# Taking 40 blank products out of TensorE's stream in a gated two-layer attention kernel

## The chip, the cores and the metric

The kernel runs on all 8 cores of one Trainium2 chip; each core computes one batch element, and the cores exchange nothing. The metric is the device time of the slowest core, in microseconds, so one core that is late sets the result.

## The reference, cut to what matters

```python
x = x + tanh(g_xattn[0]) * L0_xattn(layernorm(x), ctx, ctx)     # 16 heads of 8, causal, softmax
x = x + tanh(g_ffn[0])   * L0_ffn(layernorm(x), w8, w8_scale, b) # row-quantised to fp8, one 128x128 product
x = x + tanh(g_xattn[1]) * L1_xattn(layernorm(x), ctx, wq, wk, wv, wo, rel_bias)  # bias by distance
x = x + tanh(g_ffn[1])   * L1_ffn(layernorm(x), wg, w1, w3)      # 8 experts, gates of the top 2
```

Per core x and ctx are 256 tokens by 128 features.

## The kernel before

The 256 tokens are two blocks (c = 0, 1) of 128. For each layer and block the queries and keys are split into bf16 parts (high, middle, low) and turned by TensorE (`kT`, `qT`, lines 989 and 999). A first product of the scores, `F` (lines 1015 to 1028), only serves the row maxima `M`, which VectorE reduces (line 803). The maxima are turned (`T`, line 1038), the second product `G` (lines 1048 and 1051) gives the scores less the maxima, ScalarE exponentiates them (`E`, line 501), GpSimd or VectorE masks or weights them (`W`), and TensorE multiplies by the values (`V`, line 1070) and turns the heads back (`OT`, line 1079). `qzT` and `ff` are the turn and the product of the fp8 layer, `x2T` and `q1p` lead to the queries of layer 1, `aT`, `x3T`, `h1`, `h3`, `lg` belong to the output projection and the experts.

Every engine runs its own queue in order. The order of all steps is written out by hand in one list, `TOKENS`; each engine takes from it the steps that are its own and waits on counting semaphores. A token such as `qT.1.0.0+11` names the step and, behind the plus, a number of blank products. `take` is called at the head of each TensorE step: it waits until the step's PSUM bank has been emptied, then issues that number of products of a tile of zeros, 128x128 by 128x256 in bf16, into the bank that the step will overwrite. The waits for the step's own operands come behind it:

```python
for sem, k in freed.get(BANK[item], ()):
    pe.wait_ge(sem, k)
freed[BANK[item]] = emptied
for _ in range(BLANKS.get(item, 0)):
    mm(bank(*item)[:, 0:S], blank[:, 0:P], blank[:, 0:S], start=True, stop=True)
```

Ahead of the list stand eight more blank products, 128x512 each, which need only the tile of zeros (line 1191, `WARM = 8`). In the rows the names are the buffers: pS holds `F`, pE holds `G`, pC most of the turns and small products, pO the values' products; qA and qB are turned queries, kS turned keys, qx the split queries with their maxima.

Of the kernel before, what the change touches and what calls it, by code (L numbers as in the profile page):

```python
# [35 lines left out]
W = NT * S - P  # L36
# [9 lines left out]

TOKENS = """
q0stat.0.0 k0hi.0 q0stat.0.1 k0rest.0 q0d.0 q0stat.0.2@pool k0mid.0 pow.0.0 q0stat.1.0 q0stat.1.1 k0low.0@pool k0dup.0
qhi.0.0@act qrest.0.0 q0stat.1.2@pool kT.0.0.1+2 qdup.0.0 k0hi.1 k0dup.1 qmid.0.0 q0d.1 kT.0.0.0 qlow.0.0 kc.0.0.1.1
k0rest.1 caus kc.0.0.0.0 rmax pow.0.1 qT.0.0.1+5 tabT qT.0.0.0 kc.0.0.1.0@dve qc.0.0.1 k1p F.0.0.2 kc.0.0.0.1@dve  # L50
qhi.0.1 k0mid.1 k0low.1 qrest.0.1 qc.0.0.0@act M.0.0.2 fv qdup.0.1 tabtr tab kT.0.1.1 kc.0.1.1.0@dve qmid.0.1@act
qlow.0.1@pool F.0.0.3 M.0.0.3 fc kT.0.1.0 kc.0.1.0.1@dve T.0.0.2 kc.0.1.1.1 kc.0.1.0.0 F.0.0.0 qT.0.1.0 M.0.0.0
F.0.0.1 M.0.0.1 T.0.0.3 B.0.0.2 G.0.0.2 qT.0.1.1 qc.0.1.0@act F.0.1.1 M.0.1.1 T.0.0.0 B.0.0.3 G.0.0.3 E.0.0.2 T.0.0.1
# [5 lines left out]
k1low.0@pool kT.1.0.0 kc.1.0.0.0 x1s.0.1 M.0.1.6 T.0.1.3 W.0.1.0 G.0.1.4 kc.1.0.0.1 E.0.1.4 W.0.1.1 V.0.1.0 W.0.1.3  # L59
xd.0.0@pool wqp wqc W.0.1.2 xd.0.1 xd.0.2 V.0.1.1 OC.0.1.0 xd.0.3 fp8.0.0 B.0.1.3@dve G.0.1.7 E.0.1.7 fp8.0.1 fp8.0.2  # L60
dec.3 fp8.0.3 dec.4 fp8.0.4 dec.5 x1b.0@dve qzT.0 G.0.1.6 dec.6 E.0.1.6 qzc.0@dve x1s.0.2@pool pow.1.0 xsw.0 W.0.1.5
W.0.1.4 ff.0+3 x2.0 x2s.0.0 OT.0.1.0 W.0.1.7 W.0.1.6 V.0.1.2 x2T.0 x2s.0.1 x2s.0.2 k1mid.1@act V.0.1.3 x2c.0 q1p.0
pow.2.0 AT.0.1.0.0 AT.0.1.0.1 OC.0.1.1 qhi.1.0@act qrest.1.0 OT.0.1.1+2 qdup.1.0 k1low.1@pool kT.1.1.0 AT.0.1.1.0
AT.0.1.1.1 x1.1 x1s.1.0 x1s.1.1 xd.1.0 xd.1.1 xd.1.2 qmid.1.0@act qlow.1.0@pool qT.1.0.0+11 xd.1.3 fp8.1.0
x1s.1.2@pool pow.1.1 kc.1.1.0.0 fp8.1.1 qT.1.0.1 kc.1.1.0.1 qc.1.0.0@act kT.1.0.1 kc.1.0.1.1 F.1.0.3+5 kc.1.0.1.0
qc.1.0.1@act fp8.1.2 M.1.0.3 kT.1.1.1 fp8.1.3@pool fp8.1.4@pool kc.1.1.1.0 F.1.0.2 F.1.0.1 kc.1.1.1.1 M.1.0.2 xsw.1
qzT.1+2 F.1.0.0 T.1.0.1 M.1.0.1 qzc.1 M.1.0.0 B.1.0.1 ff.1+2 F.1.0.7 G.1.0.2 E.1.0.2 x1b.1 F.1.0.5 x2.1 x2s.1.0
x2T.1+1 x2s.1.1 x2c.1 T.1.0.0 B.1.0.0 woT x2s.1.2 pow.2.1 woTg q1p.1 qhi.1.1@act M.1.0.7 qdup.1.1 v1p v1c G.1.0.0
F.1.0.4 E.1.0.0 M.1.0.5 G.1.0.3 E.1.0.3 qrest.1.1 qmid.1.1 qlow.1.1 W.1.0.2 F.1.0.6 qT.1.1.0 qc.1.1.0@act wogp wogc
M.1.0.4 T.1.0.2+1 B.1.0.2 M.1.0.6 G.1.0.1 W.1.0.0 E.1.0.1 W.1.0.3@dve F.1.1.0+2 T.1.0.3 M.1.1.0 B.1.0.3 F.1.1.1  # L70
G.1.0.4 G.1.0.5 F.1.1.2 qT.1.1.1 E.1.0.4 E.1.0.5 qc.1.1.1@act G.1.0.6 M.1.1.1 T.1.1.0 W.1.0.1 F.1.1.3 V.1.0.0 M.1.1.2
E.1.0.6 B.1.1.0@dve G.1.1.0 F.1.1.7 G.1.0.7 E.1.1.0 W.1.0.4 M.1.1.3 M.1.1.7 F.1.1.6 E.1.0.7 V.1.0.1 T.1.1.1 G.1.1.1
M.1.1.6 W.1.0.7@dve F.1.1.5 W.1.0.5 T.1.1.3 OC.1.0.0 V.1.0.2 W.1.0.6 OT.1.0.0 V.1.0.3 B.1.1.1@dve G.1.1.2 F.1.1.4
B.1.1.3@dve AT.1.0.0.0 E.1.1.1 W.1.1.1 OC.1.0.1 W.1.1.0 E.1.1.2 M.1.1.5 G.1.1.3 E.1.1.3 OT.1.0.1 AT.1.0.0.1 G.1.1.6
M.1.1.4 AT.1.0.1.0 AT.1.0.1.1 E.1.1.6 T.1.1.2 G.1.1.7 aT.0 aTc.0 V.1.1.0 x3T.0 B.1.1.2@dve wog x3p.0 W.1.1.6@dve
E.1.1.7 G.1.1.4 W.1.1.2 G.1.1.5 E.1.1.5 x3c.0@dve h1.0.0 W.1.1.3 V.1.1.1 h1.0.1 x3.0 x3s.0.0 E.1.1.4 OC.1.1.0 x3s.0.1
x3s.0.2@pool W.1.1.5@dve pow.3.0 W.1.1.4@dve V.1.1.2 th.0.0 W.1.1.7 V.1.1.3 lg.0 th.0.1 OC.1.1.1 si.0.0 OT.1.1.0
si.0.1 OT.1.1.1 lgs.0.0 AT.1.1.0.0 rank.0.1 AT.1.1.0.1 h3.0.0 AT.1.1.1.0 AT.1.1.1.1 aT.1 aTc.1 x3T.1+4 rank.0.0 ev.0.0
rs3.0.0 x3p.1 lgs.0.1 rank.0.2 h3.0.1 rank.0.3 x3c.1 lg.1 x3.1 h1.1.0 x3s.1.0 nmr.0 ge.0 gk.0 x3s.1.1 gsum.0.0 x3s.1.2
gsum.0.1 ev.0.1 gm.0.0@act rs3.0.1 h1.1.1 rs3.0.2 pow.3.1 th.1.0 rs3.1.0 lgs.1.0 lgs.1.1 nmr.1 ge.1 rank.1.0 rank.1.1  # L80
rank.1.2 rank.1.3 gsum.0.2 th.1.1 rs3.1.1 gk.1 dg.1.0 dg.1.1 h3.1.0 si.1.0 ev.1.0 si.1.1 h3.1.1 ev.1.1 gm.0.1 s1.0
s2.0@dve gsum.1.0 rs3.1.2 s3.0@dve gsum.1.1 gsum.1.2 acc.1.0 acc.1.1 y.0 y.1
""".split()


def parse(token):
# [14 lines left out]
    pow="pool", x1b="pool", rs3="pool", nmr="pool", fv="pool", fc="pool", consts="pool", W="pool",  # L101
    caus="pool", gm="pool", s1="pool", s2="pool", s3="pool",
    k0dup="act", k0mid="act", qdup="act", tabT="act", tab="act", dist="act", k1c="act", k1hi="act", v0="act",
    gates="act", wqc="act", woTg="act", wogc="act", wog="act", v1c="act", E="act", qzc="act", x2c="act", aTc="act", x3c="act",
    ge="act", th="act", dg="act", kc="act", B="act", OC="act",
    tabtr="pe", distp="pe", k1p="pe", kT="pe", qT="pe", wqp="pe", woT="pe", wogp="pe", v1p="pe", F="pe", T="pe", G="pe", V="pe",
    OT="pe", qzT="pe", ff="pe", x2T="pe", q1p="pe", aT="pe", x3T="pe", x3p="pe", lg="pe", h1="pe", h3="pe", acc="pe",
# [1165 lines left out]
```

## Time and profile before

| | us |
|---|---|
| median of 3 runs | 68.48 (68.33 to 80.36) |
| the profiled execution's own time | 68.23 |
| span on its cores, first to last instruction | 66.3 to 66.5 |
| slowest core, TensorE busy | 57.9 of 66.5 |
| VectorE / ScalarE / GpSimd busy | 55.2 / 48.8 / 39.9 |

The span is the stretch between the first and the last instruction that the profile shows; 1.7 us of the profiled execution's time lies around it. The rows are from core 4, the slowest, unless another core is named. A matmul's duration holds its way through the array, so neighbours overlap; what a stream of them costs is the distance from start to start.

### The profile page before, as it was taken

The page shows a single profiled execution, that of the slowest core. Times are in us where ns is not written, and L with a number is a line of the kernel's source. Part 1 is how long each engine was busy: PE and PEld are TensorE (multiplying, and loading weights), DVE is VectorE, ACT ScalarE, POOL GpSimd, SP SyncE. Part 2 cuts the span into 40 slices and gives each one's busy share as a digit, 9 for nine tenths or more (in the row PEclk, how much of TensorE's full clock was granted, in tenths as well). Part 3 has the DMA queues.
Part 4 walks back from the last instruction along what each step waited for, and adds up shares of the span by engine and source line. Part 5 has one row for each costly group of instructions (what it writes and reads, how often), then busy time and mean ns, then how long its engine had stood idle before and what let it go on. Part 6 is the DMA issues. An engine that isn't in the chain of part 4 may idle for free.

```text
span 66.5 us, 2020 instructions; the slowest of 8 cores (66.3 to 66.5 us)
## 1 busy us (share of the span) xinstructions
PE 57.9 (87%) x647; PEld 38.8 (58%) x648; DVE 55.2 (83%) x169; ACT 48.8 (73%) x115; POOL 39.9 (60%) x82
## 2 busy tenths in 40 slices
PE   1997688999999998997798799999999999995850
PEld 0335666785764664795467586676683558540740
DVE  4858999999998977488999999787868688999960
ACT  0857999996797995989959999765957715698600
POOL 6976518259869638144608649999977503499000
PEclk9999999999999999999999999999999999999998
DMA  0878316999930104999899986000000000000002
GB/s 0 135 175 153 62 22 57 205 218 224 266 83 14 30 0 38 142 161 293 133 198 277 156 283 235 0 0 0 10 0 0 0 0 0 10 0 5 0 0 79
DMA packets 8442, 6.09 MB, mean 92 GB/s; under 512 B 1216, under 2 KB 8384, under 8 KB 8432
## 3 DMA queue, kind: packets, MB, share of 16 engines
q1 hardware_dynamic: 8144, 5.83, 42.8%
q10 hardware_dynamic: 288, 0.13, 1.1%
q8 instruction: 6, 0.10, 0.6%
q14 instruction: 4, 0.03, 0.2%
HBM read 5.01 MB, written 0.16 MB: 78 GB/s over the span
## 4 chain that ended last, share of the span: by engine, by line
PE 54%; DVE 23%; ACT 7%; DMA 6%; issue 5%; POOL 1%; SPq 1%; DVEq 0%
PE pO L1070 9%; PE pE L1051 7%; DMA x_s<-x 6%; DVE qx L803 5%; PE pS L1028 3%; ACT probs L501 3%; PE pC L1169 3%; PE pC L1079 3%; PE pS L1018 3%; PE pS L1169 3%; PE pC L1038 3%; PE pS L1026 3%; PE pC L1175 3%; DVE probs L860 2%; PE pO L1184 2%
## 5 line engine op out<-in xcount | busy, mean ns | idle before, releaser
L803 DVE TENSOR_REDUCE qx<-pS 128x2 bf16<-128x512 f32 (+1 forms) x28 | 18.4, 688 | 1.0 <-PE pS L1028 0.6
L622 POOL TENSOR_TENSOR probs<-probs,ebias 128x512 f32<-128x512 f32 x11 | 13.7, 1275 | 1.4 <-ACT probs L501 1.4
L501 ACT ACTIVATE probs<-pE 128x512 f32<-128x512 f32 x23 | 13.3, 599 | 1.2 <-PE pE L1051 1.0
L1051 PE MATMUL pE<-qB,kS 128*128 128x128 bf16 x96 | 9.1, 220 | 0.0
L1070 PE MATMUL pO<-probs,vals 128*9 128x128 f32 x224 | 8.7, 274 | 0.2 <-POOL probs L616 0.2
L616 POOL TENSOR_SCALAR_AFFINE_SELECT probs<-probs 128x256 f32<-128x256 f32 (+1 forms) x12 | 5.8, 495 | 4.4 <-ACT probs L501 4.3
L1051 PEld LDWEIGHTS pE<-qB,kS 128*128 128x128 bf16 x96 | 6.3, 98 | 2.4 <-ACT probs L501 1.3
L1028 PE MATMUL pS<-kS,qA 128*128 128x256 bf16 x32 | 6.1, 272 | 1.1 <-DVE qx L803 0.8
L1070 PEld LDWEIGHTS pO<-probs,vals 128*9 128x9 f32 x224 | 4.8, 89 | 3.6 <-issue 2.3
L427 ACT ACTIVATE kS<-pC 64x512 bf16<-64x512 bf16 x10 | 5.9, 587 | 0.2
L563 POOL TENSOR_TENSOR rs<-rs,minus_half 128x1 f32<-128x1 f32 x6 | 3.4, 574 | 2.8 <-DVE rs L719 2.5
L427 ACT ACTIVATE o<-pO 128x256 f32<-128x256 f32 x7 | 2.7, 385 | 3.1 <-PE pO L1070 3.1
L1191 PE MATMUL pO<-blank 128*128 128x512 bf16 x8 | 3.5, 613 | 1.4 <-POOL blank L510 1.4
L1038 PE MATMUL pC<-idb,qx 128*128 128x128 bf16 x32 | 4.4, 219 | 0.0
L973 PE MATMUL pC<-blank 128*128 128x256 bf16 x26 | 4.2, 273 | 0.1
L427 ACT ACTIVATE qB<-pC 128x256 bf16<-128x256 bf16 x9 | 3.5, 386 | 0.4
L907 DVE TENSOR_TENSOR probs<-pE,ebias 128x512 f32<-128x512 f32 x5 | 3.3, 685 | 0.4 <-ACT pE L501 0.4
L501 ACT ACTIVATE pE<-pE 128x512 f32<-128x512 f32 x5 | 2.8, 586 | 0.8 <-PE pE L1051 0.8
L1028 PEld LDWEIGHTS pS<-kS,qA 128*128 128x128 bf16 x32 | 2.3, 97 | 1.9 <-DVE qx L803 1.6
L1079 PE MATMUL pC<-idf,o 128*128 128x128 f32 x16 | 3.4, 291 | 0.0
L427 ACT ACTIVATE qA<-pC 128x512 bf16<-128x512 bf16 x5 | 3.0, 595 | 0.4
L1184 PE MATMUL pO<-ev,diag 128*128 128x128 f32 x16 | 2.3, 284 | 1.0 <-DVE ev L865 1.0
(204 smaller groups left out, 145.6 us busy)
## 6 DMA issues: line engine op xcount, KB each, us to landing
ebias<-bias_by_distance SPq DMA_DIRECT2D x8, 384.0 KB, 11.5
w_s<-w SPq DMA_DIRECT2D x2, 512.0 KB, 7.7
kS<-blank SPq DMA_DIRECT2D x4, 128.0 KB, 4.8
kS<-blank SPq DMA_DIRECT2D x1, 256.0 KB, 4.5
ctxn<-ctx_n ACTq DMA_DIRECT2D x2, 64.0 KB, 3.2
x_s<-x SPq DMA_DIRECT2D x2, 64.0 KB, 3.0
ctxt<-ctx_t SPq DMA_DIRECT2D x1, 128.0 KB, 3.7
out<-y SPq DMA_DIRECT2D x2, 64.0 KB, 1.6
```

The costliest lines, as they stand in the source:

```text
L427: nc.scalar.activation(dst, src, ACT.Copy, scale=scale).then_inc(sems[counter(kind, *at_)], 1)
L501: nc.scalar.activation(dst, bank("G", *at_)[:, :], ACT.Exp, scale=1.0 if layer else SCALE).then_inc(sems[counter(*item)], 1)
L616: signal(pool.affine_select(out=pu, in_=pu, compare_op=ALU.is_ge, fill=0.0, base=0, pattern=[[0, HG if c == 0 else 2], [1, P]], channel_mu ...
L622: signal(pool.tensor_tensor(probs[1, c][:, u], probs[1, c][:, u], bias_of(c, u), ALU.mult), *item)
L803: signal(v.tensor_reduce(dst, bank("F", layer, c, u)[:, :].rearrange("p (n k) -> p n k", n=len(hs)), AX.X, ALU.max, negate=True), "M", lay ...
L973: mm(bank(*item)[:, 0:S], blank[:, 0:P], blank[:, 0:S], start=True, stop=True)
L1028: last = mm(dst[:, j * S:(j + 1) * S], q[:, u, :], k[:, h, :], start=True, stop=True)
L1038: last = tr(dst[:, a * P:(a + 1) * P], stack_of(qx[layer], c * H + HG * g + 2 * a), idb[:, :])
L1051: last = mm(dst[:, (2 * j + kb) * P:(2 * j + kb + 1) * P], k[:, h, tokens(kb)], q[:, u, :], start=True, stop=True)
L1070: last = mm(psum["O", 0][32 * j:32 * j + DH + 1, g * P:(g + 1) * P], vals[layer][:, kb, HG * g + j, :], src, start=(kb == 0), stop=(kb == ...
L1079: last = tr(dst[:, a * P:(a + 1) * P], o[layer][:, c, hf, a * P:(a + 1) * P], idf[:, :])
L1169: signal(mm(bank(*item)[:, :], x3T[:, tokens(c)], w1_s[:, 4 * t:4 * t + 4, :].rearrange("p e d -> p (e d)"), start=True, stop=True), *item)
```

## The change

All `+n` behind tokens go: 40 blank products (2 and 5 before the first turns of keys and queries, 3 and 2 around 24 to 27 us, 11, 5, 2, 2 and 1 from there to the third layer's queries, 1 and 2 in the attention of layer 1, 4 before `x3T.1`). The eight of line 1191 stay. Nothing else differs; VectorE, ScalarE, GpSimd and SyncE have the same instructions in the same order.

```diff
-qhi.0.0@act qrest.0.0 q0stat.1.2@pool kT.0.0.1+2 qdup.0.0 k0hi.1 k0dup.1 qmid.0.0 q0d.1 kT.0.0.0 qlow.0.0 kc.0.0.1.1
+qhi.0.0@act qrest.0.0 q0stat.1.2@pool kT.0.0.1 qdup.0.0 k0hi.1 k0dup.1 qmid.0.0 q0d.1 kT.0.0.0 qlow.0.0 kc.0.0.1.1
...
-M.1.0.4 T.1.0.2+1 B.1.0.2 M.1.0.6 G.1.0.1 W.1.0.0 E.1.0.1 W.1.0.3@dve F.1.1.0+2 T.1.0.3 M.1.1.0 B.1.0.3 F.1.1.1
```

TensorE at the program's start, the change against before (`-` is taken out). Behind the eight of line 1191 come the first turns of keys (kx) and queries (qx).

```order
 L1191 MATMUL pO<-blank 128x512 x8
-L973 MATMUL pE<-blank 128x256 x2
 L989 MATMUL pE<-idb,kx 128x128 x8
-L973 MATMUL pS<-blank 128x256 x5
 L999 MATMUL pS<-idb,qx 128x128 x8
 L1084 MATMUL pO<-wk_s,ctxt 128x128 x2
```

Between the turns of keys and the turns of queries nothing stands any more.

TensorE between the two layers, from about 27 to 33 us of the trace: the turned heads of layer 0 (o), turns of keys and queries of layer 1, its first score products, and the fp8 layer's turn.

```order
 L1079 MATMUL pC<-idf,o 128x128 x2
 L989 MATMUL pC<-idb,kx 128x128 x4
-L973 MATMUL pC<-blank 128x256 x11
 L999 MATMUL pC<-idb,qx 128x128 x8
 L989 MATMUL pC<-idb,kx 128x128 x4
-L973 MATMUL pS<-blank 128x256 x5
 L1028 MATMUL pS<-kS,qA 128x256 x2
 L989 MATMUL pC<-idb,kx 128x128 x4
 L1028 MATMUL pS<-kS,qA 128x256 x4
-L973 MATMUL pC<-blank 128x256 x2
 L1121 MATMUL pC<-idb,qz 128x128
```

Eighteen blank products leave this piece; the order of the others is as it was.

TensorE late in the program, at about 55 us: the last turn of the attention's output (at), then the product that makes x3T.

```order
 L1175 MATMUL pC<-w_s,x3T 128x512
 L1143 MATMUL pC<-idf,at 128x128
-L973 MATMUL pC<-blank 128x256 x4
 L1149 MATMUL pC<-x2T,center 128x128
 L1151 MATMUL pC<-atT,wogc 128x128
```

The product of x2T and center, which needs nothing of the turn before it, now follows it at once.

## Rows read from the trace of the kernel before

**Rows 1.** The page: span, and the clock granted to TensorE in 40 slices.

```profile
span 66.5 us, 2020 instructions; the slowest of 8 cores (66.3 to 66.5 us)
PEclk9999999999999999999999999999999999999998
```

**Rows 2.** The chain that ended last, core 4: start us, us, engine, tile, line.

```profile
9.05 0.40 PE pC L989 x4
...
28.33 0.60 DVE x L939
...
37.51 0.38 PE pC L999 x4
...
38.17 0.11 PE pC L973
...
38.62 0.22 PE pS L973 x2
...
55.05 0.44 PE pC L973 x4
```

**Rows 3.** Busy us of each engine in four stretches of core 4, and granted clock.

```profile
core 4: us, PE busy (x) PEld busy (x) DVE busy (x) ACT busy (x) POOL busy (x), PEclk, DMA share, GB/s
9.00:21.00 12.00, 11.47 (x139) 7.86 (x141) 11.40 (x29) 10.35 (x25) 8.16 (x19) 1.00 0.75 151
...
27.80:34.50 6.70, 5.57 (x57) 4.42 (x58) 6.18 (x20) 5.70 (x13) 2.62 (x6) 1.00 1.00 197
34.50:37.50 3.00, 2.35 (x24) 1.88 (x23) 2.86 (x9) 2.86 (x9) 1.82 (x3) 1.00 1.01 231
...
37.50:60.00 22.50, 22.47 (x266) 14.70 (x267) 18.98 (x56) 15.89 (x37) 16.29 (x21) 1.00 0.16 44
```

**Rows 4.** The same view for the blank products of line 973 alone.

```profile
27.80:34.50 6.70, 2.95 (x21) 1.86 (x21) 1.00 1.00 197
```

**Rows 5.** TensorE's first products on core 0, in order of time.

```profile
1.41 3.59 PE L1191 MATMUL pO<-blank 128*128 128x512 bf16 x8 [1.41 <-POOL blank L510]
4.79 0.63 PE L973 MATMUL pE<-blank 128*128 128x256 bf16 x2
5.22 1.06 PE L989 MATMUL pE<-idb,kx 128*128 128x128 bf16 x8
6.07 1.12 PE L973 MATMUL pS<-blank 128*128 128x256 bf16 x5
7.03 0.61 PE L999 MATMUL pS<-idb,qx 128*128 128x128 bf16 x8
```

**Rows 6.** The same on core 5.

```profile
1.41 3.24 PE L1191 MATMUL pO<-blank 128*128 128x512 bf16 x8 [1.41 <-POOL blank L510]
...
5.17 0.62 PE L989 MATMUL pE<-idb,kx 128*128 128x128 bf16 x8 [0.30 <-POOL kx L605]
5.62 0.71 PE L973 MATMUL pS<-blank 128*128 128x256 bf16 x5
```

**Rows 7.** TensorE's last products on core 5.

```profile
62.66 1.13 PE L1184 MATMUL pO<-ev,diag 128*128 128x128 f32 x8 [0.19 <-DVE ev L865]
```

**Rows 8.** Core 5 behind them: busy of PE, PEld, DVE, ACT, POOL, then granted clock.

```profile
65.60:65.80 0.20, 0.00 (x0) 0.00 (x0) 0.00 (x0) 0.00 (x0) 0.00 (x0) 0.50 0.00 0
```

**Rows 9.** Core 4 in order of time, 27 to 39 us.

```profile
27.88 1.38 PE L973 MATMUL pC<-blank 128*128 128x256 bf16 x11
...
28.35 0.43 POOL L610 TENSOR_TENSOR qx<-rq,qx 128x128 bf16<-128x128 f32 x1 [1.41 <-ACT qx L427]
...
32.00 0.39 PE L1028 MATMUL pS<-kS,qA 128*128 128x256 bf16 x2 [0.85 <-DVE qx L803]
...
35.26 0.46 PE L1135 MATMUL pC<-wqc,x2T 128*128 128x128 f32 x2 [0.25 <-ACT x2T L427]
...
37.28 1.29 DVE L803 TENSOR_REDUCE qx<-pS 128x2 bf16<-128x512 f32 x2
...
38.67 0.38 PE L1028 MATMUL pS<-kS,qA 128*128 128x256 bf16 x2
```

**Rows 10.** Core 4 in order of time, around 55 us.

```profile
55.09 0.28 ACT L427 ACTIVATE atT<-pC 128x128 f32<-128x128 f32 x1 [1.56 <-PE pC L1143]
...
55.55 0.39 PE L1151 MATMUL pC<-atT,wogc 128*128 128x128 f32 x2
```

More of the change, by code:

```diff
@@ L48 @@
 q0stat.0.0 k0hi.0 q0stat.0.1 k0rest.0 q0d.0 q0stat.0.2@pool k0mid.0 pow.0.0 q0stat.1.0 q0stat.1.1 k0low.0@pool k0dup.0
-qhi.0.0@act qrest.0.0 q0stat.1.2@pool kT.0.0.1+2 qdup.0.0 k0hi.1 k0dup.1 qmid.0.0 q0d.1 kT.0.0.0 qlow.0.0 kc.0.0.1.1
-k0rest.1 caus kc.0.0.0.0 rmax pow.0.1 qT.0.0.1+5 tabT qT.0.0.0 kc.0.0.1.0@dve qc.0.0.1 k1p F.0.0.2 kc.0.0.0.1@dve
+qhi.0.0@act qrest.0.0 q0stat.1.2@pool kT.0.0.1 qdup.0.0 k0hi.1 k0dup.1 qmid.0.0 q0d.1 kT.0.0.0 qlow.0.0 kc.0.0.1.1
+k0rest.1 caus kc.0.0.0.0 rmax pow.0.1 qT.0.0.1 tabT qT.0.0.0 kc.0.0.1.0@dve qc.0.0.1 k1p F.0.0.2 kc.0.0.0.1@dve
 qhi.0.1 k0mid.1 k0low.1 qrest.0.1 qc.0.0.0@act M.0.0.2 fv qdup.0.1 tabtr tab kT.0.1.1 kc.0.1.1.0@dve qmid.0.1@act
@@ L61 @@
 dec.3 fp8.0.3 dec.4 fp8.0.4 dec.5 x1b.0@dve qzT.0 G.0.1.6 dec.6 E.0.1.6 qzc.0@dve x1s.0.2@pool pow.1.0 xsw.0 W.0.1.5
[L62 to L69, printed above, removed]
-M.1.0.4 T.1.0.2+1 B.1.0.2 M.1.0.6 G.1.0.1 W.1.0.0 E.1.0.1 W.1.0.3@dve F.1.1.0+2 T.1.0.3 M.1.1.0 B.1.0.3 F.1.1.1
@@ L71 @@
[L71 to L80, printed above, removed]
@@ L81 @@
-rank.1.2 rank.1.3 gsum.0.2 th.1.1 rs3.1.1 gk.1 dg.1.0 dg.1.1 h3.1.0 si.1.0 ev.1.0 si.1.1 h3.1.1 ev.1.1 gm.0.1 s1.0
-s2.0@dve gsum.1.0 rs3.1.2 s3.0@dve gsum.1.1 gsum.1.2 acc.1.0 acc.1.1 y.0 y.1
+W.0.1.4 ff.0 x2.0 x2s.0.0 OT.0.1.0 W.0.1.7 W.0.1.6 V.0.1.2 x2T.0 x2s.0.1 x2s.0.2 k1mid.1@act V.0.1.3 x2c.0 q1p.0
+pow.2.0 AT.0.1.0.0 AT.0.1.0.1 OC.0.1.1 qhi.1.0@act qrest.1.0 OT.0.1.1 qdup.1.0 k1low.1@pool kT.1.1.0 AT.0.1.1.0
+AT.0.1.1.1 x1.1 x1s.1.0 x1s.1.1 xd.1.0 xd.1.1 xd.1.2 qmid.1.0@act qlow.1.0@pool qT.1.0.0 xd.1.3 fp8.1.0 x1s.1.2@pool
@@ new lines @@
+pow.1.1 kc.1.1.0.0 fp8.1.1 qT.1.0.1 kc.1.1.0.1 qc.1.0.0@act kT.1.0.1 kc.1.0.1.1 F.1.0.3 kc.1.0.1.0 qc.1.0.1@act
+fp8.1.2 M.1.0.3 kT.1.1.1 fp8.1.3@pool fp8.1.4@pool kc.1.1.1.0 F.1.0.2 F.1.0.1 kc.1.1.1.1 M.1.0.2 xsw.1 qzT.1 F.1.0.0
+T.1.0.1 M.1.0.1 qzc.1 M.1.0.0 B.1.0.1 ff.1 F.1.0.7 G.1.0.2 E.1.0.2 x1b.1 F.1.0.5 x2.1 x2s.1.0 x2T.1 x2s.1.1 x2c.1
+T.1.0.0 B.1.0.0 woT x2s.1.2 pow.2.1 woTg q1p.1 qhi.1.1@act M.1.0.7 qdup.1.1 v1p v1c G.1.0.0 F.1.0.4 E.1.0.0 M.1.0.5
+G.1.0.3 E.1.0.3 qrest.1.1 qmid.1.1 qlow.1.1 W.1.0.2 F.1.0.6 qT.1.1.0 qc.1.1.0@act wogp wogc M.1.0.4 T.1.0.2 B.1.0.2
@@ new lines @@
+M.1.0.6 G.1.0.1 W.1.0.0 E.1.0.1 W.1.0.3@dve F.1.1.0 T.1.0.3 M.1.1.0 B.1.0.3 F.1.1.1 G.1.0.4 G.1.0.5 F.1.1.2 qT.1.1.1
+E.1.0.4 E.1.0.5 qc.1.1.1@act G.1.0.6 M.1.1.1 T.1.1.0 W.1.0.1 F.1.1.3 V.1.0.0 M.1.1.2 E.1.0.6 B.1.1.0@dve G.1.1.0
+F.1.1.7 G.1.0.7 E.1.1.0 W.1.0.4 M.1.1.3 M.1.1.7 F.1.1.6 E.1.0.7 V.1.0.1 T.1.1.1 G.1.1.1 M.1.1.6 W.1.0.7@dve F.1.1.5
+W.1.0.5 T.1.1.3 OC.1.0.0 V.1.0.2 W.1.0.6 OT.1.0.0 V.1.0.3 B.1.1.1@dve G.1.1.2 F.1.1.4 B.1.1.3@dve AT.1.0.0.0 E.1.1.1
+W.1.1.1 OC.1.0.1 W.1.1.0 E.1.1.2 M.1.1.5 G.1.1.3 E.1.1.3 OT.1.0.1 AT.1.0.0.1 G.1.1.6 M.1.1.4 AT.1.0.1.0 AT.1.0.1.1
@@ new lines @@
+E.1.1.6 T.1.1.2 G.1.1.7 aT.0 aTc.0 V.1.1.0 x3T.0 B.1.1.2@dve wog x3p.0 W.1.1.6@dve E.1.1.7 G.1.1.4 W.1.1.2 G.1.1.5
+E.1.1.5 x3c.0@dve h1.0.0 W.1.1.3 V.1.1.1 h1.0.1 x3.0 x3s.0.0 E.1.1.4 OC.1.1.0 x3s.0.1 x3s.0.2@pool W.1.1.5@dve pow.3.0
+W.1.1.4@dve V.1.1.2 th.0.0 W.1.1.7 V.1.1.3 lg.0 th.0.1 OC.1.1.1 si.0.0 OT.1.1.0 si.0.1 OT.1.1.1 lgs.0.0 AT.1.1.0.0
+rank.0.1 AT.1.1.0.1 h3.0.0 AT.1.1.1.0 AT.1.1.1.1 aT.1 aTc.1 x3T.1 rank.0.0 ev.0.0 rs3.0.0 x3p.1 lgs.0.1 rank.0.2
+h3.0.1 rank.0.3 x3c.1 lg.1 x3.1 h1.1.0 x3s.1.0 nmr.0 ge.0 gk.0 x3s.1.1 gsum.0.0 x3s.1.2 gsum.0.1 ev.0.1 gm.0.0@act
@@ L83 @@
+rs3.0.1 h1.1.1 rs3.0.2 pow.3.1 th.1.0 rs3.1.0 lgs.1.0 lgs.1.1 nmr.1 ge.1 rank.1.0 rank.1.1 rank.1.2 rank.1.3 gsum.0.2
+th.1.1 rs3.1.1 gk.1 dg.1.0 dg.1.1 h3.1.0 si.1.0 ev.1.0 si.1.1 h3.1.1 ev.1.1 gm.0.1 s1.0 s2.0@dve gsum.1.0 rs3.1.2
+s3.0@dve gsum.1.1 gsum.1.2 acc.1.0 acc.1.1 y.0 y.1
 """.split()
```

## The prediction

> **What bounds the kernel now.** I read the page first: a span of 66.5 us and a granted clock of nine tenths or more in all but the end [rows 1]. Then the chain of work that ended last, to see which engine carries which stretch [rows 2]. It enters TensorE at 9.05 us and stays there until about 21; from 28.33 it runs in VectorE (the sum x1, the quantisation, the maxima); at 37.51 it goes back to TensorE and stays until about 60. The windows say the same: TensorE is busy 11.47 of 12.0 us in the first of these stretches and 22.47 of 22.5 in the last, while in 27.8 to 34.5 it is VectorE, with 6.18 of 6.7 [rows 3]. So a blank product costs time only where TensorE carries the chain, and only if the product behind it was not waiting for something else anyway.
>
> The second thing to read is the clock, because blank products also keep the engine at work. It has two levels here, 1.2 and 2.4 GHz. The row of the page shows 1.00 from the start, but the products themselves don't: on core 0 the eight turns of keys stand from 5.22 to 6.07, 0.85 us, which is 0.106 us for 128 columns, that is 1.2 GHz [rows 5]; on core 5 the same eight take 5.17 to 5.62, 0.45 us, 2.4 GHz [rows 6]. Both cores ran their first blank product at 1.41. Core 5 got the high level within the eight of line 1191 (they take 3.24 us there against 3.59), so by about 4.2. Core 0 got it only within the five blanks that begin at 6.07: they end 0.96 us later, where five of 256 columns take 1.07 at the low level and 0.55 at the high one, so near 6.9, and until then it had run without a pause. On both, the queries' turns at 7 us are already fast, so before the change this difference between cores costs nothing.
>
> **The change part by part.** 40 products leave. One of 256 columns is 0.11 us in the chain [rows 2], so 4.4 us of TensorE time in all. What this gives back:
>
> The seven at the start: on core 5 they stand ahead of a wait for queries; on core 0 the fifth ends at 7.03 as the turns begin. Nothing is gained, since the split of the queries is what the turns need. The eleven at 27.88 hold the turns of queries until 29.09, where GpSimd's last part of them was ready at 28.78 [rows 9]: 0.3 us early, in a stretch that VectorE carries, so nothing; what hides it is VectorE's unbroken work up to 37.4, and without that cover it would be worth the 0.3. The others from 24 to 34.5 stand likewise beside VectorE or in front of waits: 0.
>
> Three blanks at 38 us are on the chain for 0.11 and 0.22 [rows 2]. The product of scores behind the last two starts at 38.67, and needs the bank that VectorE's two maxima empty, which run from 37.28 to 38.57 [rows 9]. So 0.10 is gained, not 0.33. Four blanks at 55.05 are on the chain for 0.44, but the product of line 1151 behind them needs atT, which ScalarE has ready at 55.37, and it starts at 55.55 [rows 10]: 0.18. The gain is 0.28 us; its bounds are 0 (everything is covered) and 0.77 (all seven at full price).
>
> What it costs, if the clock follows the work, has two places.
>
> The start. On core 0 (cores 1, 2, 3 and 6 are slow over the same turns) the engine is at the low level when the turns of keys end at 6.07. Now nothing follows them until the queries at 7.03. Before, the rise came after work without a pause; now there is a pause ahead of it. If the rise has to be earned again from 7.03, the nearest rows for how long that lasts are core 5, 2.8 us from the first product, and core 0, 5.5 us: the rise would come between 9.8 and 12.5. At the low level a product's distance is 0.85/0.45 = 1.9 times that at the high one, so in 2.8 us 1.5 us of work gets done and TensorE is 1.3 late; in 5.5 us, 2.6 late. TensorE's own waits in 9 to 21 take up 0.53 of it [rows 3], and no later stretch up to 28 has an engine idle enough to take the rest. I take 0.9, near the lower end, because the work after 7 us is dense, as it was on core 5; bounds 0 (it rises anyway) and 2.1.
>
> The sparse stretch. From 27.8 to 34.5 TensorE is busy 5.57 of 6.7 us, and 2.95 of that are blanks [rows 4]: what is left, 2.6, is under two fifths. Nowhere else does real work leave so much of TensorE empty. In the trace the clock fell only behind the last work: on core 5 the last eight products, 1.13 us from 62.66, end at 63.8 [rows 7], and at 65.6 the clock is at 0.50 [rows 8]. Ahead of that fall the engine was idle for 1.8 us, behind two bursts with gaps. A pause of 0.85 at 32.00 [rows 9], among blanks, did not bring it down. The stretch without blanks lies between the two. If the clock falls in it, most of the price is hidden: 2.6 us of work becomes some 4.9, in 6.7. What is not hidden are the steps on the way from x2 to the third-layer queries, whose last part opens the chain in TensorE at 37.51: four turns and products such as line 1135, 0.46 us at the high level [rows 9], each some 0.1 longer, 0.4; and whatever of the low level reaches past 37.5, where every us of it loses 0.47. For 1.3 us that is 0.6. Sum 1.0; bounds 0.2 (it falls early and is back before 35) and 3.0 (0.4 and 5.5 us past 37.5).
>
> The Trainium skill, in "TensorE: Matmul & The Clock Gate", section on the PE-mode transpose, says that transposes do not count as busy for the clock in the way products do. That speaks against the change, because of the 29 real operations in the piece of TensorE's order between the layers 23 are turns; by it the fall is certain and the sum is the one below. The same page's table of goals asks only that there be no long idle between bursts; the longest here is about 1.3 us, so by that rule the clock stays and the time is the first rival's. No row before the change decides between the two.
>
> **The sum.** The profiled execution took 68.23, its span 66.5 and 1.7 around it; the median is 0.25 above it, and I count from the median. 68.48 - 0.28 + 0.9 + 1.0 = 70.1 us. Both losses fall on the same cores, since each core meets the sparse stretch and the slowest one counts. A difference under 2%, 1.4 us, is about what a measurement of this kernel can't tell from none.
>
> **The rivals.** First: the clock never notices. For it: pauses of 0.85 us in the trace changed nothing, and on core 0 the eight products at line 1191 ran 3.4 us unbroken before anything is taken out. Then only the gain is left: 68.48 - 0.28 = 68.2. It decides if the rise on cores 0 to 3 and 6 comes at 7 us as before and the clock stays at 1.00 between 28 and 37.
>
> Second: only the start costs. The sparse stretch has products every few tenths of a us and no idle like the 1.8 us at the end. Then 68.48 - 0.28 + 0.9 = 69.1.
>
> Third: the low level comes more often or stays longer: on cores like 5, which rose early, the pause from 6.1 to 7 us grows to 5.6 to 7 and the clock falls again right behind, or the fall in the sparse stretch holds deep into the attention of layer 1. With the upper bounds of one of the two, 68.48 - 0.28 + 0.9 + 3.0 = 72.1.
>
> Fourth, faster by more than 2%: the seven blanks on the chain count in full and the earlier turns let VectorE begin its maxima sooner. 0.77 from the first; the second would need another 0.6 from the 0.3 at 28.8, and VectorE's queue is full there (6.18 of 6.7). 67.1 at best.
>
> **How the numbers follow.** The forecast, both losses, 0.43, with 69.3 to 71.2 as its own range; no notice 0.13; only the start 0.26; longer 0.15; faster 0.03. The limit for slower is 69.85. The forecast lies above it in two thirds of its share, the third rival wholly, the second in a tenth: 0.29 + 0.15 + 0.03, rounded up to 0.50 because its terms add on the slowest of eight cores. Same is 0.46, faster 0.04. The range reaches from the first rival's 68.2 down to 68.1, and up to 72.3 for the third.
>
> **What the profile after would show.** On some cores the queries' turns at 7 us take 1.06 us in place of 0.61, and the first fast product comes near 10; if they stay at 0.61 the start's term is 0. A granted clock below 1.00 between 28 and 38 shows the second; where it stays at 1.00, that term is 0. The maxima at 28 to 37 stay back to back if the fall is hidden. Line 1151 of the last block starts 0.18 nearer to its turn. The forecast is wrong if spans of all cores are within 0.5 us of before, or if the clock is low over a stretch that TensorE carries from end to end.

## The result, and the profile after

The changed kernel takes 69.91 us (median of four runs, 69.65 to 70.24), the kernel before on the same chip 68.41 (median of four runs, 68.19 to 80.36). The run of 80.36, in which the cores were disturbed, is left out of the ratio, and the other three have a median of 68.33. The ratio is 1.0229, 95% interval 1.0203 to 1.0254: slower by 1.5 us. The spans carry it: the slowest core's is 67.9 to 68.5 us in the four runs, against 66.4 to 67.0 in the 40 runs of the kernel before that stand beside the experiments. What lies around the span is 1.71 to 1.80, against 1.67 to 1.76 before.

The page of the profiled execution (70.24 us), to be held against [rows 1]. In each row of the slices a digit is a fortieth of the span:

```profile
span 68.5 us, 1946 instructions; the slowest of 8 cores (66.5 to 68.5 us)
...
PEclk9999757999999999999975799999999999999999
```

The clock row of this core (core 1) has two dips, at 7 to 11 and at 35 to 38 us; before the change it had none. They are the two places of the prediction. The bracket at the end of the first line is as telling: the eight cores run one program, and their spans now spread over 2.0 us where they spread over 0.2.

**The start.** TensorE's first products on core 5, in order of time (start us, us, engine, line, operation, tile, count, and in brackets the idle time ahead and what ended it). They answer to [rows 6]:

```profile
1.41 3.60 PE L1191 MATMUL pO<-blank 128*128 128x512 bf16 x8 [1.41 <-POOL blank L510]
5.37 1.01 PE L989 MATMUL pE<-idb,kx 128*128 128x128 bf16 x8 [0.36 <-POOL kx L605]
7.21 1.01 PE L999 MATMUL pS<-idb,qx 128*128 128x128 bf16 x8 [0.83 <-DVE qx L741]
...
10.84 0.39 PE L1024 MATMUL pS<-kS,qA 128*128 128x128 bf16 x4
```

The keys' and the queries' turns both take 1.01 us for eight, and the first products at the high level come near 10.8: the clock had not risen before the pause at 6.4 to 7.2, and had to be earned after it. Core 1 in the same execution:

```profile
1.41 3.28 PE L1191 MATMUL pO<-blank 128*128 128x512 bf16 x8 [1.41 <-POOL blank L510]
5.36 0.61 PE L989 MATMUL pE<-idb,kx 128*128 128x128 bf16 x8 [0.68 <-POOL kx L605]
6.96 0.61 PE L999 MATMUL pS<-idb,qx 128*128 128x128 bf16 x8 [0.99 <-DVE qx L741]
...
9.15 0.63 PE L1024 MATMUL pS<-kS,qA 128*128 128x128 bf16 x4
...
11.64 0.39 PE L1024 MATMUL pS<-kS,qA 128*128 128x128 bf16 x4
```

This one had risen within line 1191 (3.28 us against 3.60), ran its turns fast, and then lost the level: four products of line 1024 take 0.63 at 9.15 and 0.39 at 11.64. Its own windows show the low level as a granted clock of 0.50, twice (busy us of PE, PEld, DVE, ACT, POOL with counts, then granted clock, DMA share, GB/s):

```profile
7.70:11.00 3.30, 3.26 (x19) 2.45 (x20) 2.37 (x7) 2.11 (x6) 0.49 (x2) 0.50 0.47 43
...
35.00:38.30 3.30, 3.27 (x18) 2.77 (x17) 2.43 (x8) 2.03 (x6) 1.79 (x2) 0.50 1.01 232
38.50:60.00 21.50, 21.19 (x268) 13.87 (x265) 18.05 (x51) 15.15 (x37) 14.59 (x17) 1.00 0.13 42
```

How late each core is after the start is read at the first product of line 1114, which all of them reach at 19.7 to 20.0 before the change. The same line on core 2, and on core 5:

```profile
19.77 1.03 PE L1114 MATMUL pC<-onehot_s,tab 32*16 32x512 f32 x2
...
21.03 1.03 PE L1114 MATMUL pC<-onehot_s,tab 32*16 32x512 f32 x2
```

Cores 1 and 5 are 1.3 us late, the other six are not late at all.

**The sparse stretch.** The windows of core 0, a core that lost nothing at the start, answering to the same three stretches in [rows 3]:

```profile
27.80:34.50 6.70, 4.17 (x36) 2.64 (x37) 6.19 (x19) 5.32 (x12) 2.62 (x6) 0.93 0.99 211
34.50:37.50 3.00, 2.97 (x20) 2.56 (x19) 2.14 (x7) 2.52 (x8) 1.79 (x2) 0.58 1.01 209
37.50:60.00 22.50, 22.19 (x265) 14.18 (x264) 18.95 (x56) 16.17 (x39) 15.73 (x21) 1.00 0.08 20
```

In 27.8 to 34.5 VectorE is as busy as before (6.19, was 6.18): what the low level costs there is hidden. In the next 3 us TensorE is full (2.97, was 2.35) and VectorE has 2.14 in place of 2.86: here TensorE is the one waited for. The windows of 28 to 38 us on cores 0, 2 and 5, where before the change all eight cores show a clock of 1.00 and 8.28 or 8.29 us of PE:

```profile
28.00:38.00 10.00, 7.64 (x61) 5.59 (x61) 8.67 (x25) 8.14 (x20) 4.41 (x8) 0.83 0.99 213
...
28.00:38.00 10.00, 7.84 (x65) 5.70 (x66) 9.22 (x26) 8.48 (x21) 4.85 (x9) 0.83 0.99 214
...
28.00:38.00 10.00, 7.86 (x52) 5.15 (x52) 8.28 (x24) 8.00 (x19) 4.30 (x8) 0.66 1.02 208
```

All eight cores fell once. What it costs is read as the distance from line 1114 to the opening of the second layer's attention, four products of line 999, which [rows 2] show at 37.51 on core 4. Line 1114 on core 4 before the change:

```profile
19.99 1.03 PE L1114 MATMUL pC<-onehot_s,tab 32*16 32x512 f32 x2
```

The distance was 17.52. The rows of line 999 on cores 2, 6, 1 and 5 of the changed kernel:

```profile
37.39 0.38 PE L999 MATMUL pC<-idb,qx 128*128 128x128 bf16 x4 [0.21 <-DVE qx L741]
...
37.89 0.38 PE L999 MATMUL pC<-idb,qx 128*128 128x128 bf16 x4
...
39.24 0.38 PE L999 MATMUL pC<-idb,qx 128*128 128x128 bf16 x4
...
39.33 0.38 PE L999 MATMUL pC<-idb,qx 128*128 128x128 bf16 x4
```

With line 1114 at 19.77, 19.76, 21.10 and 21.03 the distances are 17.62, 18.13, 18.14 and 18.30: the stretch costs 0.1, 0.6, 0.6 and 0.8 us. Core 2 was low from 28.6 to 32.1, while VectorE and ScalarE had the chain; cores 6 and 1 from 33.6 and 35.0 for 3.4 us, over the steps from x2 to the queries; core 5 from 31.2 to 38.05. The chain of core 6 shows what isn't hidden (start us, us, engine, tile, line):

```profile
33.50 0.50 PE pS L1028 x2
...
35.53 0.77 PE pC L1135 x2
36.30 0.87 PE pC L1084 x4
```

Line 1135 stood at 0.46 in [rows 9], beside VectorE's work. Before the change (first line, core 4) VectorE came to the queries' next part without a wait. On core 6 it now waits 0.75 us for ScalarE's copy of the queries, and ScalarE waits for line 1135 (the brackets at the ends):

```profile
36.15 0.35 DVE L737 SCALAR_TENSOR_TENSOR rq<-pC,rs,qx 128x128 f32<-128x128 f32 x1
...
36.34 0.37 ACT L427 ACTIVATE qx<-pC,rs 128x128 bf16<-128x128 f32 x1 [0.37 <-PE pC L1135]
...
36.73 0.35 DVE L737 SCALAR_TENSOR_TENSOR rq<-pC,rs,qx 128x128 f32<-128x128 f32 x1 [0.75 <-ACT qx L427]
```

Behind line 999 next to nothing is lost: from there to the end are 29.1 to 29.3 us on every core, 29.0 to 29.1 before. Core 5 is thus 1.3 + 0.8 late, 68.4 against 66.3 us, and the slowest two cores, 1 and 5, are those on which both losses meet.

### The profile page after: what moved, and what is told of

It is laid out like the page before. It is cut to its first block, busy times and chain, and to the rows that moved or that the text cites. A ratio compares the mean times of both kernels' runs of the same rounds, so it can differ in the third digit from the quotient of the medians.

```text
span 68.5 us, 1946 instructions; the slowest of 8 cores (66.5 to 68.5 us)
## 1 busy us (share of the span) xinstructions
PE 57.8 (84%) x608; PEld 37.6 (55%) x608; DVE 55.6 (81%) x169; ACT 49.0 (72%) x115; POOL 39.9 (58%) x82
## 4 chain that ended last, share of the span: by engine, by line
PE 61%; ACT 17%; DMA 5%; SPq 5%; issue 4%; DVE 4%; POOL 1%; DVEq 0%
PE pO L1070 9%; PE pE L1051 7%; ACT kS L427 6%; PE pS L1028 5%; DMA wk_s<-wk 5%; SPq L381 5%; ACT probs L501 4%; PE pC L1169 3%; PE pC L1038 3%; PE pC L1079 3%; PE pS L1018 3%; PE pS L1169 3%; PE pS L1026 3%; PE pC L1175 3%; ACT qA L427 2%
## 5 line engine op out<-in xcount | busy, mean ns | idle before, releaser
L1038 PE MATMUL pC<-idb,qx 128*128 128x128 bf16 x32 | 4.5, 225 | 0.0
L610 POOL TENSOR_TENSOR qx<-rq,qx 128x128 bf16<-128x128 f32 x2 | 0.9, 426 | 4.9 <-ACT qx L427 4.9
L999 PE MATMUL pC<-idb,qx 128*128 128x128 bf16 x24 | 2.2, 218 | 1.1 <-POOL qx L610 1.1
```

The lines of the kernel that those rows point to most:

```text
L1038: last = tr(dst[:, a * P:(a + 1) * P], stack_of(qx[layer], c * H + HG * g + 2 * a), idb[:, :])
```

## Experiments

All have the reference's computation whole; they differ in blank products alone. Where the edit says "before" the kernel before is the starting point, else the changed one. In the order list a `+n` behind an entry puts n blanks ahead of it.

**Start blanks back** (7 blanks).

```diff
-kT.0.0.1
+kT.0.0.1+2
-qT.0.0.1
+qT.0.0.1+5
```

> The changed kernel with the 2 and 5 blank products ahead of the first turns put back. Theory (the clock is lost in two places, separately): the high level holds from 7.1 us on all cores and none of them is slow between 7 and 11 us; every core still falls once between 28 and 35. Cores that only fell there took 66.5 to 67.2 us in the changed kernel's profile, so the slowest is near 67.3 and the time near 69.0, some 1% above before. Rival (the losses come from how the steps' timing shifts against the transfers, not from the clock): the seven blanks end ahead of the queries anyway, so nothing comes back and the time stays at 69.9. Second rival (the start is the only loss): 68.4.

Measured: 70.13 against 68.35 us, 1.0309 (1.0260 to 1.0358); slowest spans 67.3 to 67.5, one at 68.3. By its time it is no better than the changed kernel, by its spans it is 0.8 us better than that: the time outside the span is 2.7 to 3.0 us here (last section). No core is low at 7 to 11. In the stretch of 28 to 38 the cores part, in one execution of one program. Core 0 and core 7:

```profile
28.00:38.00 10.00, 7.11 (x67) 4.95 (x68) 9.44 (x26) 8.74 (x21) 5.15 (x9) 1.00 1.00 209
...
28.00:38.00 10.00, 7.53 (x57) 5.37 (x58) 8.72 (x26) 8.49 (x19) 4.41 (x8) 0.83 0.99 219
```

Cores 0 to 2 never fell and end at 66.3 us; cores 3 to 7 fell and end at 67.0 to 67.3. Expected was a fall on every core. From line 1114 to line 999 are 17.53 us on core 0 (19.74 to 37.27) and 18.24 on core 7 (19.93 to 38.17), and 18.13 to 18.22 on the other four that fell: a fall costs 0.6 to 0.7 here. The time was expected near 69.0; what it has above that is the time outside the span.

**Middle blanks back** (21 blanks, those of [rows 4]).

```diff
-qT.1.0.0 ... F.1.0.3 ... qzT.1 ... ff.1 ... x2T.1
+qT.1.0.0+11 ... F.1.0.3+5 ... qzT.1+2 ... ff.1+2 ... x2T.1+1
```

> The changed kernel with the 21 blank products between 27.8 and 34.5 us put back (11, 5, 2, 2, 1). Theory (two separate places): granted clock 1.00 from 11 to 60 us on every core; cores that are at the low level around 7.5 to 11 us, when there are such, still end 1.3 us late, so the slowest is near 67.8 and the time 69.3 to 69.6, and executions without such a core are at 68.3. Rival (the middle carries the whole loss): 68.3 in all runs. Rival (timing against transfers): 69.9 as in the changed kernel.

Measured: 69.82, 1.0205 (1.0177 to 1.0234); slowest spans 67.3 to 67.6, most other cores 66.2 to 66.4; 1.00 between 28 and 38 on all eight of the profiled execution. Time outside the span 2.15 to 2.49. Core 0, the slow one of the profiled execution, at the start:

```profile
5.37 1.01 PE L989 MATMUL pE<-idb,kx 128*128 128x128 bf16 x8 [0.36 <-POOL kx L605]
6.93 1.01 PE L999 MATMUL pS<-idb,qx 128*128 128x128 bf16 x8 [0.55 <-DVE qx L741]
```

So the start's loss stands by itself, by the spans on one to three cores in each run, and the 21 blanks take away the middle's.

**The seven on the chain taken out** (before, 33 blanks).

```diff
-T.1.0.2+1 ... F.1.1.0+2 ... x3T.1+4
+T.1.0.2 ... F.1.1.0 ... x3T.1
```

> The kernel before without only the seven blank products that stand on the chain (1 and 2 at 38 us, 4 at 55 us). By the prediction's gain term the granted clock stays at 1.00 and the time is 0.28 us below before, 0.4%; if all seven count at full price 0.77 us, 1.1%; if what stands behind them waits for other things anyway, 0.

Measured over 12 runs: 68.46, 1.0020 (1.0002 to 1.0039). The gain of 0.28 us isn't there, and the spans agree: the slowest is 66.6 us in the mean of these runs and of the 23 of the kernel before beside them. Core 1 around 55 us, answering to [rows 10]:

```profile
54.52 0.27 PE L1143 MATMUL pC<-idf,at 128*128 128x128 f32 x1
...
54.71 0.46 PE L1149 MATMUL pC<-x2T,center 128*128 128x128 f32 x2
...
55.16 0.30 PEld L1151 LDWEIGHTS pC<-atT,wogc 128*128 128x128 f32 x2 [0.18 <-ACT atT L427]
55.16 0.49 PE L1151 MATMUL pC<-atT,wogc 128*128 128x128 f32 x2
55.54 0.49 PE L1156 MATMUL pC<-wog,atT 128*128 128x128 f32 x2
55.86 1.02 PE L1175 MATMUL pC<-w_s,x3T 128*128 128x512 f32 x2
```

Line 1151 is 0.64 behind line 1143 where it was 0.77, so 0.13 nearer, as forecast in kind. But line 1156 is 1.02 behind line 1143 and was 1.01, and line 1175 is 1.34 and was 1.33. The load of atT as weights (0.30 us) is the likely reason. On core 4 of the kernel before:

```profile
55.32 0.39 PE L1149 MATMUL pC<-x2T,center 128*128 128x128 f32 x2
55.44 0.30 PEld L1151 LDWEIGHTS pC<-atT,wogc 128*128 128x128 f32 x2
```

There the load ran while the product of line 1149, which the blanks had pushed back, still took its time. Without the blanks that product is just over when the load starts at 55.16, and the load stands in the open. At 38 us the product of line 1028 comes 1.34 us behind the start of the maxima, where it came 1.39, yet the next turn of line 999 stands 2.78 us behind that start and stood 2.79.

**Turns in place of blanks** (before; each blank becomes two turns of 128 columns).

```diff
-mm(bank(*item)[:, 0:S], blank[:, 0:P], blank[:, 0:S], start=True, stop=True)
+for half in range(2):
+    tr(bank_b(*item)[:, half * P:(half + 1) * P], blank[:, 0:P], idb[:, :])
```

> The kernel before with each of the 40 blank products replaced by two blank turns of 128 columns each, which take TensorE as long. If turns keep the clock up as products do, the clock is as before and the time within 0.5% of it. If they do not count, the clock falls in the sparse stretch on every core and some cores are slow at 7 to 11 us, and the time is near the changed kernel's 69.9.

Measured: 68.49, 1.0025 (1.0010 to 1.0040); slowest spans 66.7 to 67.0. Core 4:

```profile
28.00:38.00 10.00, 8.36 (x107) 7.08 (x106) 9.38 (x27) 8.74 (x21) 4.93 (x9) 1.00 1.01 205
```

The granted clock stays at 1.00 on all eight cores with 80 turns of the tile of zeros where 40 products of it were. Here turns keep the clock up as products do.

**Middle blanks out** (before, 19 blanks).

```diff
-qT.1.0.0+11 ... F.1.0.3+5 ... qzT.1+2 ... ff.1+2 ... x2T.1+1
+qT.1.0.0 ... F.1.0.3 ... qzT.1 ... ff.1 ... x2T.1
```

> The kernel before without only the 21 blank products between 27.8 and 34.5 us. Theory (start and middle are two separate losses of about 1 us of span each): granted clock below 1.00 in 28 to 38 us on most cores, 1.00 elsewhere, spans 66.3 to 67.5, slowest core 0.9 us longer than before. If the middle's loss exists only where the start has made a core late: spans of 66.6 at most. Time outside the span: 1.7 us if the extra 0.6 to 1 us that the two kernels with 7 and 21 blanks showed comes from the length of TensorE's program, since 19 blanks lie between these two this should show it too, 2.3 or more; if it comes with particular blank products, 1.7.

Measured: 69.45, 1.0136 (1.0095 to 1.0177); slowest spans 67.3 to 67.4, one at 67.5, outside them 1.98 to 2.19. In the profiled execution cores 1, 3, 5 and 6 fell, the other four didn't. Core 0 and core 3:

```profile
28.00:38.00 10.00, 7.02 (x68) 4.99 (x69) 9.44 (x26) 8.74 (x21) 5.16 (x9) 1.00 0.98 199
...
28.00:38.00 10.00, 7.53 (x58) 5.42 (x58) 8.54 (x26) 8.11 (x19) 4.40 (x8) 0.83 1.05 212
```

From line 1114 to line 999 are 17.51 us on core 0 (19.74 to 37.25) and 18.22 on core 3 (19.86 to 38.08). That is 0.7 between two cores of one execution, and the other three that fell lose 0.6 to 0.7. Core 2 ends at 67.1 without a fall: its queries' turns begin at 7.60 in place of 6.92, behind a longer wait for VectorE's queries, and line 1114 stands at 20.43. So not every late core is one whose clock was low. The slowest span is 0.7 longer than that of the kernel before in the same set (67.35 against 66.7), and 0.3 lies around it.

**Start blanks out** (before, 33 blanks).

```diff
-kT.0.0.1+2 ... qT.0.0.1+5
+kT.0.0.1 ... qT.0.0.1
```

> The kernel before without only the 7 blank products ahead of the first turns. Theory: one or more of the eight cores is at 1.2 GHz somewhere from 7 to 11 us and ends 0.9 to 1.2 us late, granted clock 1.00 in 28 to 38 us, time 69.3. If the start's loss needed the middle's: 68.5. With 33 blanks, as many as the kernel that lost only those on the chain and showed 1.8 us outside the span, the time outside should be 1.8 too.

Measured: 69.50, 1.0147 (1.0113 to 1.0181); slowest spans 67.6 to 67.9, outside 1.76 to 1.83. Cores 1, 6 and 7 rose only at 10.06, 10.66 and 10.25, the other cores end at 66.3 to 66.7; 1.00 from 28 to 38 on all. Core 7:

```profile
5.36 1.01 PE L989 MATMUL pE<-idb,kx 128*128 128x128 bf16 x8 [0.36 <-POOL kx L605]
7.34 0.91 PE L999 MATMUL pS<-idb,qx 128*128 128x128 bf16 x7 [0.97 <-DVE qx L741]
...
20.89 1.03 PE L1114 MATMUL pC<-onehot_s,tab 32*16 32x512 f32 x2
```

The start alone costs 1.0 us of the slowest span (67.7 against 66.7), by line 1114 on core 7 (20.89 against 19.88), and up to 0.1 around it. Cores 3 and 4 ran the turns of keys as slowly (1.01 us), rose at 6.5, in the pause, and lost nothing.

**Two blanks joined to one** (before; two of 256 columns become one of 512, 23 instructions).

```diff
-for _ in range(BLANKS.get(item, 0)):
+n = BLANKS.get(item, 0)
+for width in [2 * S] * (n // 2) + [S] * (n % 2):
```

> The kernel before with every two blank products of 256 columns joined to one of 512: 23 instructions in place of 40, the same columns. The clock should be as before (1.00) and the spans 66.3 to 66.8. If the extra time outside the span comes from where TensorE's program ends in its blocks of 256 instructions, 23 blanks put a fetch of instructions behind the last work, as 7 and 21 did, and the time is 0.5 to 0.9 above before with the same spans; if it belongs to a clock that has changed, the time is as before.

Measured: 69.03, 1.0084 (1.0056 to 1.0112). The clock stays at 1.00 throughout, so with the same columns the number of instructions isn't what holds it. The slowest spans are 66.9 to 67.5, 0.4 longer than before in the mean, and the time outside is 1.77 to 2.13; why the spans grow is open.

**Of the middle only the eleven left** (before without the middle's other 10; 30 blanks).

```diff
-F.1.0.3+5 ... qzT.1+2 ... ff.1+2 ... x2T.1+1
+F.1.0.3 ... qzT.1 ... ff.1 ... x2T.1
```

> The kernel before without the 5, 2, 2 and 1 blank products of the sparse stretch; the 11 ahead of the queries' turns stay, so 30 of 40. If how full the whole stretch is decides, the clock still falls on some cores after 31 us and their spans are 67; if the longest pause decides (the eleven fill it), the clock stays at 1.00 and the time is 68.4 plus up to 0.2 outside the span.

Measured: 69.40, 1.0151 (1.0102 to 1.0201); slowest spans 67.2 to 67.6, outside 1.99 to 2.23. The longest pause stays filled and the fall comes all the same, in the profiled execution on core 1 alone, in the other runs on more:

```profile
28.00:38.00 10.00, 8.47 (x68) 6.24 (x67) 8.62 (x26) 8.40 (x19) 4.41 (x8) 0.83 0.99 205
```

The longest wait of TensorE in the stretch is 0.8 us here and 1.1 in the changed kernel. So the longest pause alone is not what brings the clock down. That the stretch as a whole is what counts fits this, but no run separates it from where in the stretch the other ten blanks stood.

**Start blanks back, and 33 blanks behind the last real product** (40 blanks again).

```diff
+for _ in range(33):
+    mm(psum["C", 0][:, 0:64], blank[:, 0:P], blank[:, 0:64], start=True, stop=True)
```

> The kernel with only the start's 7 blank products, and 33 more of 64 columns behind TensorE's last real product, where nothing waits for them before the output has left: 40 again, as before. If the extra 1.0 us outside the span of the kernel with 7 blanks comes from a block of TensorE's instructions that is fetched behind the last work, the length of before takes it away: spans near 67.4 as there, 1.7 us outside, time 69.1 in place of 70.1. If it comes with the clock's fall or with the run, it stays at 2.7 outside and 70.1.

Measured: 69.72 (69.37 to 69.92), 1.0201 (1.0173 to 1.0229), slowest spans 67.6 to 68.1, outside 1.77 to 1.83. The first experiment had 2.7 to 3.0 outside: 0.9 us or more is gone. The spans are 0.2 to 0.6 longer, and the chain that ended last on core 7 now goes through the 33 products of 64 columns:

```profile
64.38 1.13 PE L1235 MATMUL pC<-blank 128*128 128x64 bf16 x33
```

**The changed kernel and 7 blanks at its end** (7 blanks).

```diff
+for _ in range(7):
+    mm(psum["C", 0][:, 0:64], blank[:, 0:P], blank[:, 0:64], start=True, stop=True)
```

> The changed kernel with 7 short blank products of 64 columns behind TensorE's last real product. The clock and the spans (67.9 to 68.5) should be as in the changed kernel. If the program's length decides the time outside the span, it is 2.7 us as in the kernel with 7 blanks at the start, and the time 70.9; if not, 1.75 and 69.9.

Measured: 70.19 (69.72 to 70.42), 1.0252 (1.0207 to 1.0298), slowest spans 68.0 to 68.4, outside 1.72 to 2.04. It has as many TensorE instructions as the first experiment, and not its 2.7: the count alone doesn't set the size.

## Why the prediction was right, and where it was not

The sum, 70.1 us, stands against 69.91, a loss of 1.6 against 1.5. That it lies so near is partly luck: the gain that isn't there (0.28) and what the sparse stretch was given too much (0.3) cancel. Its terms:

**The gain, 0.28: wrong, it is 0.** The step that failed is that a product that may start earlier brings its followers along. Line 1151 did start 0.13 nearer to its turn, of 0.18 forecast, and the next product gave it back. The likely reason is the load of weights that had been hidden and no longer was. The lower bound of 0 was the right value.

**The start, 0.9: right in place, near in size, wrong in the cores.** The forecast named the cores that rise late (0 to 3 and 6), and held that a core at the low level when the turns of keys end has to earn the rise again behind the pause. In the clock records of the traces, cores 0, 3, 4 and 6 of the changed kernel rose at 5.6 to 6.3, during the turns of keys and ahead of the pause, and lost nothing. Two others lost: core 5, whose clock came only at 10.7, which is the forecast's mechanism, and core 1, which had it by 4.2 and lost it at 7.65, which is what the third rival told of cores like 5. Four profiled executions lack the start blanks: this one and those of the second, sixth and tenth experiments. In them 14 of the 32 cores ran all eight turns of keys slow (1.01 us). Five of these lost; the other nine rose at 6.3 to 6.6, some within the pause, and lost nothing. Three more cores had risen by 4.9 and fell at 7.6 to 8.3. So the pause is a risk, not a certainty, and the late cores aren't fixed.

In size, the low level lasted 3.5 us on core 5 and 3.4 on core 1, where the forecast had 2.8. By its 0.47 us for each us that is 1.6; 1.3 was left at line 1114, so waits took up some 0.3 (0.4 in the forecast). Alone the start cost 1.0 us of the slowest span with only the start blanks out, and 0.8 with the middle blanks back (67.4 against 66.6 in the mean).

**The sparse stretch, 1.0: right in kind, high in size.** The granted clock fell between 28 and 38 on every core of the profiled execution. It cost 0.1 to 0.8 there, by where the fall lay, and 0.6 to 0.7 on the falling cores of the experiments that isolate it. All of this lies ahead of line 999: the hops from x2 to the queries, forecast at 0.4, are on the chain at the low level, as lines 1135 and 1084 show on core 6. The term that was too large is the reach past 37.5. 0.6 was forecast for 1.3 us of it, and it is 0: the low level was over on every core before its second attention opened (38.4 against 39.2 on core 1, the latest).

The forecast also misread how empty the stretch is. It took the 2.95 us of blanks from 5.57 and got 2.6, but the busy times of neighbours overlap, so a difference of busy times isn't what stays behind. With those blanks out and the clock at 1.00 (core 0 of the fifth experiment) TensorE is busy 4.18 us:

```profile
27.80:34.50 6.70, 4.18 (x40) 2.63 (x40) 6.18 (x19) 5.66 (x12) 2.62 (x6) 1.00 0.98 187
```

**Both losses on the same core: shown for the profiled execution.** Cores 1 and 5 carry both there. Alone they cost 1.0 and 0.7 us of the slowest span; together it is 67.9 to 68.5, 68.2 in the mean of four runs, against 66.6: 1.6, where the two add up to 1.7. The reason that was given, that each core meets the sparse stretch, doesn't hold in every run: in two of the other three, two cores each end at 66.3 or 66.4 us with a mean clock of 0.995 to 0.998, where one fall alone gives 0.975.

The first rival (the clock never notices, 68.2) fell in every kernel with blanks left out at either place. The second (only the start, 69.1) fell with the blanks of the middle taken out alone. The third's mechanism was there on core 1, at the price of the other core's start loss and not at 72.1. The fourth fell with the seven blanks.

On turns, the prediction set the rule of the Trainium skill, "TensorE: Matmul & The Clock Gate", section on the PE-mode transpose, beside the 23 turns of this stretch; by it the fall was certain. The fall came, but that rule isn't borne out as its reason: 80 blank turns held the clock at 1.00 and the time at 68.49. That page and the measurement differ, and the measurement decides. The table of goals on the same page of the Trainium skill, by which no long idle between bursts is enough, would have kept the clock here. It fell with no wait of TensorE above 1.1 us in the stretch, and with the eleven blanks left in the longest pause none above 0.8.

What stays open: which core falls in which run. In one execution of one program, three cores passed the stretch untouched and five did not. In the first and the fifth experiment the nine cores that fell had risen at 5.85 us or later, and the seven that didn't by 5.5; but in the ninth, two cores that had risen at 4.8 and 5.1 fell too. No experiment here controls the moment of the rise, and the slowest core counts.

## What to carry to other kernels

Before blank work is taken out of TensorE, look for every place where the clock level is being earned or held and real work leaves gaps. The price is what the chain's own steps lose at the low level, and it is paid on whichever core of the eight is worst. Blanks that are on the chain may still be free, if the load of the next weights is hidden behind the work that they push back. Read spans and the time around them apart: the kernel with seven blanks at the start has the shorter span and the longer time than the same kernel with 33 more blanks at its end (67.4 and 70.13 us against 67.8 and 69.72).

## What the runs showed of the hardware

The time outside the span wasn't constant. It is 1.67 to 1.76 us in the kernel before, 1.71 to 1.80 in the changed one, and 2.7 to 3.0 with the seven start blanks back. In that kernel a fetch of instructions lies behind the span. The transfers of core 0 from the end of its span on, in the first experiment (66.3 to 70 us):

```profile
DMA packets 1, 0.02 MB, mean 4 GB/s; under 512 B 0, under 2 KB 0, under 8 KB 0
...
q8 instruction: 1, 0.02, 1.6%
```

The same stretch of the kernel before:

```profile
DMA packets 0, 0.00 MB, mean 0 GB/s; under 512 B 0, under 2 KB 0, under 8 KB 0
```

By the number of blanks the time outside is 1.75 us (0), 2.7 to 3.0 (7), 2.0 to 2.2 (19), 2.15 to 2.5 (21), 1.8 to 2.1 (23), 2.0 to 2.2 (30), 1.7 (40), and for the two kernels of 33 blanks 1.8 in one and 1.8 to 2.2 in the other. The 33 blanks at the end moved that packet into the span, to 63.8 us, and took 0.9 us off. But the packet isn't enough for a price. Seven blanks at the end of the changed kernel, with the packet again behind the span, cost 0 to 0.3 only, and without the start blanks the slowest core has it behind its span at 68.6 us with 1.8 outside. Nor does it seem to be needed: the kernel without the seven blanks on the chain has its last such packet at 57 us in its profiled execution, well inside, and 1.8 to 2.2 outside over its runs. That the time outside depends on how many TensorE instructions there are and where is shown; that the fetch is what costs it is not, and what sets its size is open. It also means that the times of the experiments with 7 and 21 blanks overstate what the clock costs them, which is why the losses above are taken from spans.
